# Key scores from a folded weight matrix, with tokens as output rows

## What was changed

For each group of columns the kernel first computes, once, Wk times the features ("fold": 16 fp32 matmuls in the set-up, from a transposed Wk that is a further input of 1 MB), and splits it into HI and LO. A step of the key pass then takes a quarter of the tokens (output rows) and half of the head columns: 6 matmuls of 512 columns with Wk for the squares, and 6 of 512 columns with the folded matrix for the scores. ScalarE squares the first product, VectorE sums the squares over each head in fp32, takes the maximum of the scores and writes the scaled score minus the sum. The copies, LO parts and matmuls of the projection and of the squares are gone from the key pass. Scores have four banks, projections two. The partition maximum of batch b is now made at the end of the pass of batch b, and GpSimd's LO parts of the exponentials stand alone at the head of its pass. The loads and the modulation matmuls of the set-up are laid out anew. The query phase keeps its work.

```diff
 SQ_UP = 1.0 / 256
+KEY_SQ = math.sqrt(0.5) * DN / W_UP
...
-KEY_BANKS = ((0, 1), (2, 3), 4)
...
 QUERY_BANKS = ((0, 4), (1, 1), 2)
 K_BANKS = Y_BANKS = H2_BANKS = (6, 5)
 G_BANKS = (2, 6, 5, 6)
...
             sp.dma_start(idx_s[:, :], idx.rearrange("(a n) -> a n", a=1)).then_inc(s_idx, 16)
             sp.dma_start(c_s[:, :, :], cT.rearrange("(c p) b -> p c b", p=P)).then_inc(s_small, 16)
             sp.dma_start(wmod_s, wmod.rearrange("(c p) n -> p c n", p=P)).then_inc(s_small, 16)
-            sp.dma_start(wk_f[:, :, :], wk.rearrange("(c p) n -> p c n", p=P)).then_inc(s_wk, 16)
-            sp.wait_ge(c_pool, 1)
+            sp.wait_ge(c_pf, 1)
             sp.dma_start(pfeat_f[0:DH, 0:M], pT).then_inc(s_pre, 16)
             sp.dma_start(pfeat_f[DH:P, M:P], pT).then_inc(s_pre, 16)
+            sp.dma_start(wkT_f, wkT.rearrange("(a p) d -> p a d", p=P)).then_inc(s_wkT, 16)
+            sp.dma_start(wk_f[:, :, :], wk.rearrange("(c p) n -> p c n", p=P)).then_inc(s_wk, 16)
             sp.dma_start(wq_f, wq.rearrange("(c p) n -> p c n", p=P)).then_inc(s_rest[0], 16)
             sp.dma_start(wi_f, wiT.rearrange("(c p) n -> p c n", p=P)).then_inc(s_rest[1], 16)
...
             def key_lower(u, q):
                 pool.wait_ge(s_kh, 4 * u + q + 1)
-                lower(kexp[:, LO, 2 * q:2 * q + 2, :, :], scores[:, 2 * q:2 * q + 2, :, :], kexp[:, HI, 2 * q:2 * q + 2, :, :]).then_inc(s_kl if q else s_kl0, 1)
+                lower(kx[:, LO, q, :], k_sc[:, q, :], kx[:, HI, q, :]).then_inc(s_kl, 1)
...
             def keys(b, par, has_u, has_next):
-                for s in range(PR):
-                    if has_u and s == 0:
-                        batch_max(b - 1)
-                    square_lower(8 * b + s, s)
-                    if has_u and s in KEY_STEPS[1:]:
-                        key_lower(b - 1, KEY_STEPS.index(s))
-                    if not has_u and 1 <= s < 7:
-                        src, hi, lo, _ = late_weight(s - 1)
-                        pool.wait_ge(w_hi, s + 1)
+                if has_u:
+                    for q in range(TC):
+                        key_lower(b - 1, q)
+                    x_lower(b, par)
+                else:
+                    for k in range(6):
+                        src, hi, lo, _ = late_weight(k)
+                        pool.wait_ge(w_hi, k + 3)
                         lower(lo, src, hi).then_inc(w_lo, 1)
-                    if has_next and s == 3:
+                        if k == 3:
+                            ln_power(b + 1)
+                if has_next:
+                    if has_u:
                         ln_power(b + 1)
-                    if has_next and s in (6, 7):
-                        h_lower(b + 1, s - 6, hT_of(b + 1))
-                if has_next:
-                    x_lower(b + 1, 1 - par)
+                    for c in range(DC):
+                        h_lower(b + 1, c, hT_of(b + 1))
+                batch_max(b)
...
+            def key_product(s, b, w, dst):
+                j, half = s // 2, s % 2
+                for a in range(3):
+                    st, mv = PARTS[a]
+                    for c in range(DC):
+                        op = pe.matmul(dst[:, :], hT[:, b, st, c, j * P:(j + 1) * P], w[:, mv, c, half * T:(half + 1) * T],
+                                       start=(a == 0 and c == 0), stop=(a == 2 and c == DC - 1))
+                return op
...
             def features(u, par, k):
                 half, c = k // 2, k % 2
-                if c == 0:
-                    if half == 0:
-                        pe.wait_ge(s_kl0, u + 1)
-                    pe.wait_ge(s_kl, 3 * u + 2 * half + 1)
                 if k == 0:
+                    pe.wait_ge(s_kl, 4 * u + 4)
                     pe.wait_ge(s_xl, u + 1)
...
+            mod_columns((0, 1, 2, 3), 5)
+            pe.wait_ge(p_pf, 1)
+            pe.wait_ge(s_wkT, 16)
+            for half in range(2):
                 for c in range(DC):
-                    op = pe.matmul(bank[5 if ch < 4 else 4][:, ch * B:(ch + 1) * B], wmod_s[:, c, ch * P:(ch + 1) * P], silu_c[:, c, :], start=(c == 0), stop=(c == DC - 1))
-                if ch in (3, 9):
-                    op.then_inc(p_mod, 1)
-            for g, col in enumerate((2 * D, 5 * D)):
-                for c in range(DC):
-                    op = pe.matmul(bank[3][0:B, g * D:(g + 1) * D], silu_c[:, c, :], wmod_s[:, c, col:col + D], start=(c == 0), stop=(c == DC - 1))
-            op.then_inc(p_mod, 1)
-            pe.wait_ge(p_gate, 1)
-            pe.wait_ge(w_lo, 1)
...
             def keys(b, par, has_u, has_next):
 
                 pe.wait_ge(s_hT, 2 * (b + 1))
                 for s in range(PR):
                     n = 8 * b + s
+                    if not has_u and s < 2:
+                        pe.wait_ge(w_lo, s + 1)
+                        pe.wait_ge(p_fl, 2 * s + 2)
                     if has_u or s >= 2:
-                        pe.wait_ge(s_pl, n - 1)
-                    project(n, s, b, wk_s, KEY_BANKS)
-                    if has_u or s >= 2:
-                        diag(n - 2, (s - 2) % PR, KEY_BANKS, first=not has_u and s == 2)
-                    if has_u or s >= 1:
-                        if has_u or s >= 3:
-                            pe.wait_ge(s_ss, n - 2)
-                        score(n - 1, (s - 1) % PR, KEY_BANKS)
-                    if has_u:
-                        u = b - 1
-                        if s >= 4:
-                            features(u, 1 - par, s - 4)
-                        if s == 7:
-                            sums(u, 1 - par)
-                            contexts(u)
+                        pe.wait_ge(s_ksq, n - 1)
+                    key_product(s, b, wk_s, bank[KQ_BANKS[s % 2]]).then_inc(s_kq, 1)
+                    if has_u or s >= 4:
+                        pe.wait_ge(s_kss, n - 3)
+                    elif s == 3:
+                        pe.wait_ge(p_modT, 1)
+                    key_product(s, b, wkp_s, bank[KS_BANKS[s % 4]]).then_inc(s_kdd, 1)
+                    if has_u and s >= 4:
+                        features(b - 1, 1 - par, s - 4)
+                    if has_next and s == 4:
+                        pe.wait_ge(s_xhat, b + 2)
+                        transpose_x(0, bank[KM_BANK])
                     if has_next and s == 5:
-                        pe.wait_ge(s_xhat, b + 2)
-                        transpose_x(0, bank[6])
-                    if has_next and s == 6:
                         pe.wait_ge(s_hh, 4 * (b + 1) + 2)
-                        transpose_x(1, bank[6])
+                        transpose_x(1, bank[KM_BANK])
+                    if not has_u and s == 5:
+                        mod_columns((6, 7, 8, 9), KF_BANK)
+                    if not has_u and s == 6:
+                        pe.wait_ge(p_modT, 2)
+                        gate_rows()
+                if has_u:
+                    if has_next:
+                        pe.wait_ge(s_hh, 4 * (b + 1) + 4)
+                    sums(b - 1, 1 - par, KM_BANK)
+                    contexts(b - 1, KM_BANK)
 
...
+            def fold_hi(half):
+                for c in range(DC):
+                    act.wait_ge(p_fold, 2 * half + c + 1)
+                    act.activation(wkp_s[:, HI, c, T * half:T * (half + 1)], bank[FOLD_BANKS[half][c]][:, :], ACT.Copy, scale=FOLD_UP).then_inc(p_fh, 1)
...
+            def key_square(n, s, early):
+                act.wait_ge(s_kq, n + 1)
+                if not early:
+                    act.wait_ge(s_kdg, n - 1)
+                act.activation(sq_f[s % 2][:, :], bank[KQ_BANKS[s % 2]][:, :], ACT.Square, scale=KEY_SQ).then_inc(s_ksq, 1)
 
             def key_exp(u, q):
                 if q == 0:
                     act.wait_ge(s_nr, u + 1)
-                part = scores[:, 2 * q:2 * q + 2, :, :]
-                act.activation(part, part, ACT.Exp, bias=neg_ref[:, :]).then_inc(s_ke, 1)
+                act.wait_ge(s_kss, 8 * u + 2 * q + 2)
+                act.activation(k_sc[:, q, :], k_sc[:, q, :], ACT.Exp, bias=neg_ref[:, :]).then_inc(s_ke, 1)
                 act.wait_ge(s_ke, 4 * u + q + 1)
-                act.activation(kexp[:, HI, 2 * q:2 * q + 2, :, :], part, ACT.Copy).then_inc(s_kh, 1)
+                if q == 0:
+                    at_least(act, s_sum, u)
+                act.activation(kx[:, HI, q, :], k_sc[:, q, :], ACT.Copy).then_inc(s_kh, 1)
...
-            def keys(b, par, has_u, has_next):
+            def keys(b, has_u, has_next):
                 for s in range(PR):
-                    if not has_u or s > 0:
-                        projection(8 * b + s, s, KEY_BANKS, early=not has_u and s < 2)
-                    if has_u and s in KEY_STEPS:
-                        key_exp(b - 1, KEY_STEPS.index(s))
+                    key_square(8 * b + s, s, early=not has_u and s < 2)
+                    if has_u and s < 3:
+                        key_exp(b - 1, s + 1)
                     if not has_u and 1 <= s < 7:
```

(171 more changed lines are left out.)

115 lines of the change are left out of this document (63 added, 52 removed).

## What the kernel has to compute

```python
dn = data.shape[-1] ** (-0.25)
dd = jnp.einsum('bhnd,md->bhnm', dn * data, P)
diag = (jnp.sum(data * data, axis=-1) * 0.5 * dn * dn)[..., None]
if is_query:
    mx = jnp.max(dd, axis=-1, keepdims=True)
else:
    mx = jnp.max(dd)
return ratio * (jnp.exp(dd - diag - mx) + EPS)
...
h = _layernorm(x, axis=-1) * (1 + ca) + sa
q, k, v = (proj(Wq), proj(Wk), proj(Wv))
qp = softmax_kernel(q, P, is_query=True)
kp = softmax_kernel(k, P, is_query=False)
k_cumsum = kp.sum(axis=-2)
ctx = jnp.einsum('bhnm,bhne->bhme', kp, v)
```

## The kernel as it stood

| What | Value |
|---|---|
| time of the three runs | 1103.67, 1096.42, 1103.47 us; median 1103.47 |
| span of the profiled execution | 1099.8 us |
| 0 to 75 us (set-up, batch 0): TensorE busy, granted clock | 41.16 us, 0.86 |
| 120 to 440 us (key phase): TensorE, VectorE, ScalarE, GpSimd busy | 227.54, 163.74, 141.78, 123.77 us |
| 120 to 440 us: granted clock | 0.85 |
| 500 to 1000 us (query phase): TensorE busy, granted clock | 440.77 us, 0.98 |

### One profiled run, no edit

The page is one execution under the profiler, slowest core; times in us unless marked ns, Lnnn a source line. Parts: engine busy times, 40 slices in busy tenths (PEclk is TensorE's granted clock), DMA queues, the critical chain, the costliest instruction groups (busy, mean ns, idle before and its releaser), DMA issues.

```text
span 1099.8 us, 20909 instructions
## 1 busy us (share of the span) xinstructions
PE 868.6 (79%) x7688; PEld 585.5 (53%) x7688; DVE 715.3 (65%) x1497; ACT 571.8 (52%) x936; POOL 546.4 (50%) x465
## 2 busy tenths in 40 slices
PE   5538585859585859598798898898888988988777
PEld 4315444445353535366557657567476575575544
DVE  4867373637364644456877977878769777787534
ACT  3716353535353444555475584674755746737522
POOL 4715252525252523644556465575564664754613
PEclk9868797979797979799899999999999999999889
DMA  8200000000000000001000000000000001000000
GB/s 266 103 0 21 1 20 1 19 0 19 0 19 0 0 1 1 1 1 36 30 1 1 30 25 16 37 0 29 24 0 29 24 4 48 0 29 24 1 24 20
DMA packets 10684, 24.86 MB, mean 23 GB/s; under 512 B 2034, under 2 KB 5114, under 8 KB 10642
## 3 DMA queue, kind: packets, MB, share of 16 engines
q1 hardware_dynamic: 10642, 24.29, 6.6%
HBM read 20.07 MB, written 4.22 MB: 22 GB/s over the span
## 4 chain that ended last, share of the span: by engine, by line
issue 32%; DVE 20%; PE 17%; POOL 16%; ACT 11%; DMA 1%; SPq 1%; POOLq 0%; DVEq 0%; ACTq 0%
POOL kexp L402 5%; POOL sq L402 4%; PE bank L571 4%; DVE work L1325 3%; PE bank L536 3%; POOL work L465 3%; DVE qsum L1328 2%; ACT wk_s L979 2%; ACT bank L984 2%; ACT proj L899 2%; DVE wk_s L1368 2%; POOL x_in L483 2%; DVE sq L1117 2%; ACT sq_f L902 2%; PE bank L772 1%
## 5 line engine op out<-in xcount | busy, mean ns | idle before, releaser
L402 POOL TENSOR_TENSOR sq<-sq_f,sq 128x512 f16<-128x512 f32 x128 | 160.9, 1259 | 222.5 <-DVE sq L1117 164.4
L1113 DVE SCALAR_TENSOR_TENSOR proj<-bank,proj 128x512 f16<-128x512 f32 x128 | 87.8, 686 | 68.2 <-ACT sq_f L902 67.3
L555 PE MATMUL bank<-head_half,sq 128*128 128x2 f16 x1024 | 44.6, 164 | 101.4 <-POOL sq L402 92.0
L545 PE MATMUL bank<-pfeat,proj 128*128 128x128 f16 x1536 | 114.5, 228 | 11.8 <-DVE proj L1113 11.8
L899 ACT ACTIVATE proj<-bank 128x512 f16<-128x512 f32 x128 | 75.5, 590 | 82.9 <-PE bank L536 82.7
L402 POOL TENSOR_TENSOR w<-work,w 128x512 f16<-128x512 f32 x64 | 77.7, 1214 | 80.5 <-ACT w L995 80.5
L536 PE MATMUL bank<-hT,wk_s 128*128 (+1 forms) x384 | 105.1, 416 | 8.2 <-POOL hT L402 6.4
L545 PEld LDWEIGHTS bank<-pfeat,proj 128*128 128x128 f16 x1536 | 98.5, 102 | 21.1 <-issue 6.7
L571 PE MATMUL bank<-kexp,xhat 128*128 128x512 f16 x384 | 95.7, 403 | 14.4 <-POOL kexp L402 13.8
L555 PEld LDWEIGHTS bank<-head_half,sq 128*128 128x128 f16 x1024 | 40.3, 97 | 125.3 <-POOL sq L402 101.8
L1121 DVE TENSOR_REDUCE mx<-bank 128x8 f32<-128x512 f32 x128 | 87.2, 681 | 21.6 <-PE bank L545 21.4
(11 more groups left out here) (159 smaller groups left out, 1689.0 us busy)
## 6 DMA issues: line engine op xcount, KB each, us to landing
x_in<-in_L_attn_x SPq DMA_DIRECT2D x16, 512.0 KB, 3.2
out_x<-xhat SPq DMA_DIRECT2D x8, 512.0 KB
row_a<-rows_scratch SPq DMA_DIRECT2D x8, 256.0 KB, 3.5
scores<-in_wmod SPq DMA_DIRECT2D x1, 1536.0 KB, 6.9
featT<-in_L_attn_Wk SPq DMA_DIRECT2D x1, 1024.0 KB, 9.2
kexp<-in_L_attn_Wq SPq DMA_DIRECT2D x1, 1024.0 KB, 10.1
kexp<-in_wi_t SPq DMA_DIRECT2D x1, 1024.0 KB, 12.0
featT<-in_wo_t SPq DMA_DIRECT2D x1, 1024.0 KB, 6.4
```

What stands on the lines that cost most here:

```text
L402: return pool.tensor_tensor(out, value, hi, ALU.subtract)
L545: op = pe.matmul(bank[banks[1][p % 2]][:, j * P:(j + 1) * P], proj[p % 2][:, st, j * P:(j + 1) * P], pfeat[:, mv, :], start=(a == 0), stop ...
L1113: dve.scalar_tensor_tensor(out=proj[p % 2][:, LO, :], in0=bank[banks[0][p % 2]][:, :], scalar=1.0 / W_UP, in1=proj[p % 2][:, HI, :], op0=A ...
```

## Expected

A chain through all engines was taken to pace the key phase, TensorE afterwards. A batch goes from 52.4 to 52.4 - 12.3 + 3.4 + 1.5 = 45.0 us; 1103.5 - 52 = about 1051 us; predicted 1048, range 1018 to 1078 us.

## On the chip

Faster: a run takes 4.0% less time than it did.

| Kernel | Median | Runs | Span of the profiled execution |
|---|---|---|---|
| before (the runs beside those of the change) | 1102.07 us | 4 | 1099.8 us |
| after | 1056.95 us | 4 | 1055.0 us |

The ratio is 0.9595, with a 95% interval of 0.9565 to 0.9626: 45 us off. Medians and ratios leave out two executions, one of the changed kernel with two score banks at 3082 us and one of the kernel before at 4239 us.

A forecast was written before the change was run, and what follows sets the result against it.

The forecast's parts named there:

- The 12.3 us wait goes: Key phase: TensorE's wait once a batch for GpSimd's LO part before summing squares, 12.3 us, was expected to go.
- Four score banks let TensorE work through the maximum: Key phase: TensorE would run up to four score banks ahead, over sums and contexts, while the partition maximum is made.
- 3.4 us more of matmuls a pass and 1.5 us of a new wait at the transposes: Key pass: step matmuls 2.58 us against 2.16, 3.4 us more a batch; transposes behind the next batch's normalisation add 1.5.
- The set-up costs 4 us and the first batch gives as much back: Set-up: fold and 1 MB more loads cost some 4 us; batch 0, with less ScalarE and GpSimd work, returns about that.
- The query phase stays: Query phase, after the key passes: claimed to stay as it was, with no term in the sum.
- The rival, the same wait coming back in another place (1131 us): Key phase: VectorE's stop and GpSimd's exponentials delay score writes, 12.3 us waiting returns; about 1131 us; slower by over 1%: 0.04.
- a higher clock: TensorE: a clock above 0.85, if it idles less, may take some more off the sum of about 1051 us.

## Afterwards

### Why the prediction was right, and where it was off

The forecast was 1048 us, 1018 to 1078; 1056.95 us was measured.

**Main cause.** TensorE stood 12 us in every key pass before the summing of squares, since GpSimd, which made the LO part of the squares, was away for about 14 us around each maximum over the partitions (6.1 us idle before it, 7.3 us after it, 0.4 us for itself, in the pass that was looked at). The change takes the squares from GpSimd, and the pass went from 52.4 to 43.7 us. That this is the cause, and not the lighter step, is shown twice. With only the LO part of the keys' squares left out of the old kernel (GpSimd's work on it and TensorE's four short matmuls a step), the time was 1051.0 us, as low as with the whole change. With the maximum over the partitions replaced by a copy in both kernels, the old one took 1020.4 us and the changed one 1034.0 us, and their passes were both 40.8 us: without those idle stretches the change gains nothing in the passes and costs 13.6 us behind them.

**The 12.3 us wait goes: right.** It went, and 2.4 us of waiting for the sums behind the maximum, which the forecast did not have, took a small part of its place. The forecast named the 6 us before the maximum and the exponential parts behind it as what held GpSimd. The second was wrong: after the maximum GpSimd sat idle for 7.3 us with nothing to wait for that the profile shows, and its next work was the squares.

**Four score banks let TensorE work through the maximum: wrong.** With two banks the changed kernel took 1057.3 us, the same. During the maximum TensorE does features, sums and half of the contexts, which the new order puts there, and stops at the other half, which needs a copy of VectorE behind the maximum.

**3.4 us more of matmuls a pass and 1.5 us of a new wait at the transposes: right in kind.** Over five whole passes TensorE's busy time rose by 1.0 us a pass (38.1 to 39.0), and by 3.0 us (35.9 to 38.8) where neither kernel idles at a maximum. The gap is the clock: the old kernel's own matmuls took 38.1 us a pass at a granted clock of 0.85 and 35.9 us at 0.99. The wait at the transposes rose from 0.6 to 2.5 us. TensorE's idle time fell by 10.7 us a pass, as summed (12.3 less 1.5), but this is partly luck: the new 2.4 us for the sums was not in the forecast, nor was the end of a wait of 2.3 us for exponential parts, and the two cancel. In sum the pass came to 43.7 us where 45.0 were forecast.

**The set-up costs 4 us and the first batch gives as much back: right in kind, too large.** No measurement stood behind the 4 us. The first key product began 2.0 us later (24.1 us, 22.1 before), and from there to the first maximum the changed kernel took 2.7 us less, so the maximum came at 67.9 us (68.7 before), though at the end of its pass and no longer one step into the next. TensorE waited 12.3 us in that pass for the normalised second batch.

**The query phase stays: this step failed.** It was the term left at zero, and what lies behind the last batch maximum grew by 16.7 us. 6.1 us of it lie between the last maximum and the start of the query iterations. They are mostly work that moved: the sums and contexts of a batch now come after the next maximum, so one set of them left the seven passes that were counted and stands here (TensorE is busy for 11.7 us in this stretch, about 3 before). 10.0 us are a loss in the first iteration (66.9 to 76.9 us). With token quarters as the unit of the exponentials, the first features need all four quarters; with head pairs the old kernel needed only two of the four parts. TensorE waited 8.9 us for the fourth. With these parts made one step earlier the wait was 2.6 us and the iteration 70.7 us. The total then read 1055.0 us, which the intervals do not tell from 1057.0.

**The rival, the same wait coming back in another place (1131 us), did not come true:** the waits left in the pass add up to about 5 us, not 12.

Together: 7 x 7.4 = 52 us were forecast for the passes and 60.8 us came (about 6 us of them moved work), zero was forecast for the set-up with the first batch and 0.8 us came, and zero behind the passes, where 16.7 us were lost: 44.9 us in place of 52. The forecast had also taken off some 3 us for a higher clock, which was not worked out. So 1048 stood 9 us below the measurement, and that it came so near owes something to a gain and a loss that were both missed.

### What to carry to other kernels

Look at what an engine in order does around an operation that is seldom used: here one GpSimd maximum booked with 0.4 us took the engine away for 14 us, and it was enough that TensorE no longer waited for GpSimd in that stretch. Before a step is rewritten, take the one dependence out of the old kernel and time it: here that gave as much as the whole rewrite. When the order of an output is turned (tokens by quarters, not heads by pairs), follow its readers to the end of the phase, as a reader that sums over the turned dimension now waits for the last piece.

### What the runs showed of the hardware

- The idle stretch after the partition maximum, 6.8 to 7.7 us in the two kernels until the next ordinary GpSimd operation, was not expected; the profile names no releaser for it. With a GpSimd copy in its place both stretches are gone (0.62 us to the next operation, which waits for VectorE).
- A tiny VectorE operation was stretched to the length of a GpSimd one beside it. In the changed kernel:

```profile
389.60 2.17 DVE L1381 TENSOR_SCALAR k_cur<-k_cur,scale_cur 128x8 f32<-128x8 f32 x1
389.62 2.13 POOL L428 TENSOR_TENSOR kexp<-scores,kexp 128x1024 f16<-128x1024 f32 x1
```

The same operation takes 0.23 us in the kernel before, where GpSimd idles at that point. The Trainium skill, "SBUF — State Buffer", section "Who interferes with whom", has VectorE's two-port modes and GpSimd share one pair of ports, held by one of them for the whole instruction; the 2.17 us beside 2.13 us agree in length, while the trace does not show in which mode this VectorE operation ran. It lies on the way to the first query rows, 3.3 us of which (388.5 to 391.8 us) took 0.5 us before.
